# Sorting 200,000 edges in chunks of 1280 instead of 1152 in a graph layer on one core

## The diff under test

A chunk takes ten columns instead of nine, 1280 edges, and 126 runs instead of 120. A batch has 80 columns instead of 72; there are 20 batches instead of 22 and 160 scatters instead of 176. The sort's larger buffers reach further into `R`, so `UNDER` moves from 26 to 36: 14 instead of 24 rows of `R` are filled during the sort, 36 instead of 26 after it.

```diff
-JT = 9
+JT = 10
 CH = 8
 STREAMS = 2
 BATCH = JT * CH
...
-KP = 120
+KP = 126
...
-UNDER = 26
+UNDER = 36
```

## The computation

```python
support = x @ weight
msgs = edge_val[:, None] * support[edge_col]
agg = jax.ops.segment_sum(msgs, edge_row, num_segments=N_NODES)
return jax.nn.relu(agg + bias + x)
```

## Where the time went without the edit

| what | us |
|---|---|
| median of 3 runs | 2943.56 (2935.27 to 2948.46) |
| span of the profiled execution | 2939.4 |
| PE, DVE, ACT, POOL busy in the span | 2289.1, 1884.9, 1300.7, 2055.0 |
| sort: first scatter to the end of the last | 71.0 to 409.6 |

### Profiler output for the unedited kernel

The page is one execution under the profiler, slowest core; times in us unless marked ns, Lnnn a source line. Parts: engine busy times, 40 slices in busy tenths (PEclk is TensorE's granted clock), DMA queues, the critical chain, the costliest instruction groups (busy, mean ns, idle before and its releaser), DMA issues.

```text
span 2939.4 us, 44733 instructions
## 1 busy us (share of the span) xinstructions
PE 2289.1 (78%) x11688; PEld 1707.4 (58%) x11688; DVE 1884.9 (64%) x4491; ACT 1300.7 (44%) x2940; POOL 2055.0 (70%) x2007
## 2 busy tenths in 40 slices
PE   5677738877777887877978869778788665999997
PEld 4555525555554664655656546556466444888886
DVE  8888936655556658567586586766766637565422
ACT  4555206554543444534444435435444421555543
POOL 1676767777777777777777777777777773566653
PEclk8888758999978988998989889889899775999999
DMA  4321045444443444444444444444444346565552
GB/s 146 94 63 52 19 97 133 123 130 120 113 126 103 113 127 120 114 119 125 114 119 112 125 119 112 119 111 128 119 107 119 112 147 231 119 135 126 107 103 40
DMA packets 405672, 334.97 MB, mean 114 GB/s; under 512 B 252201, under 2 KB 348471, under 8 KB 405303
## 3 DMA queue, kind: packets, MB, share of 16 engines
q0 software_dynamic: 101824, 238.13, 29.6%
q10 hardware_dynamic: 233431, 41.78, 8.0%
q1 hardware_dynamic: 70176, 52.20, 6.3%
HBM read 273.05 MB, written 53.29 MB: 111 GB/s over the span
## 4 chain that ended last, share of the span: by engine, by line
POOL 45%; issue 16%; PE 14%; DMA 8%; DVE 2%; SPq 1%; ACT 0%; DVEq 0%; POOLq 0%
POOL rows L826 44%; DMA rows<-support,t_dst 6%; PE ps L1265 5%; PE ps L1253 5%; DMA out<-y_w,zt 1%; PE ps L1071 1%; PE ps L1238 1%; POOL out L868 1%; PE ps L1207 1%; SPq L686 1%; PE ps L1139 0%; PE ps L1147 0%; POOL routed L847 0%; DVE R L1872 0%; PE ps L1200 0%
## 5 line engine op out<-in xcount | busy, mean ns | idle before, releaser
L826 POOL DMA_INDIRECT rows<-support,t_dst x1576 | 1523.8, 967 | 484.4 <-issue 454.3
L1071 PE MATMUL ps<-rows,hot 128*128 x3248 | 914.6, 433 | 350.4 <-SPq L682 226.8
L1872 DVE TENSOR_TENSOR R<-R,ps 128x256 f32 x1624 | 682.3, 420 | 624.8 <-PE ps L1071 426.9
L1071 PEld LDWEIGHTS ps<-rows,hot 128*128 128x128 f32 x3248 | 670.0, 215 | 579.9 <-issue 487.8
L1422 ACT ACTIVATE hot<-is_low,t_w 128x128 f32<-128x128 bf16 x1624 | 690.9, 513 | 199.7 <-DVE is_low L1857 111.0
L804 POOL DMA_INDIRECT slots<-rec,st_pos x176 | 243.2, 1382 | 157.3 <-ACT rec L1335 72.1
L868 POOL DMA_INDIRECT out<-y_w,zt x105 | 166.7, 1588 | 165.7 <-DVE y_w L2256 80.5
L1265 PE MATMUL ps<-w_all,h_t 128*128 x840 | 196.2, 387 | 2.3 <-DVE y_w L2256 2.3
L1253 PE MATMUL ps<-zt_t,w_sel 128*128 128x256 f32 (+1 forms) x912 | 195.2, 368 | 1.8 <-issue 1.0
L1253 PEld LDWEIGHTS ps<-zt_t,w_sel 128*128 128x128 f32 x912 | 164.3, 193 | 22.7 <-issue 2.4
L1139 PE MATMUL ps<-xnT,w_sb 128*128 128x512 f32 (+1 forms) x416 | 175.3, 574 | 0.0
(11 more groups left out here) (320 smaller groups left out, 2809.9 us busy)
## 6 DMA issues: line engine op xcount, KB each, us to landing
rows<-support,t_dst POOLq DMA_INDIRECT x1576, 2.7
zt<-routed SPq DMA_DIRECT2D x48, 268.0 KB, 3.0
xa<-in_x ACTq DMA_DIRECT2D x23, 512.0 KB
xin<-in_x SPq DMA_DIRECT2D x16, 384.0 KB
support<-sup_sb ACTq DMA_DIRECT2D x16, 384.0 KB, 2.7
xf<-in_x ACTq DMA_DIRECT2D x12, 512.0 KB
resid<-fin ACTq DMA_DIRECT2D x12, 512.0 KB, 4.2
out<-work SPq DMA_DIRECT2D x12, 512.0 KB, 5.0
```

Source lines behind the costliest of these rows:

```text
L826: pool.indirect_dma_start(out=rows[:, (w + 1) % RINGW, :], out_offset=None, in_=support, in_offset=bass.IndirectOffsetOnAxis(ap=t_dst[:, w ...
L1071: last = pe.matmul(ps[q][:, t * D:(t + 1) * D], lhsT=hot[o][:, q * 2 + t, :], rhs=rows[:, ds(slot[q * 2 + t], 1), :].rearrange("p a d -> p ...
L1872: dve.tensor_tensor(out=there, in0=there, in1=ps[q][:, t * D:(t + 1) * D], op=ALU.add).then_inc(carried, 1)
```

## Measured

The kernel now needs 0.7% less time.

The changed kernel takes 2921.3 us (median of 4 runs, 2916.53 to 2929.71) against 2943.11 of the kernel before: ratio 0.993, 95% interval 0.9915 to 0.9945. The forecast was 2923.

A forecast was written before the change was run, and what follows sets the result against it. The prediction took POOL, issuing scatters, to bound the sort; its end moves from 409.6 to 389.1 us, the fills cost or gain nothing, so 2943.6 - 20.5 = 2923 us, with a range of 2910 to 2942.

The forecast's parts named there:

- POOL is the clock of the sort: Sort, all three stretches: POOL's scatters set the pace, 1.89 us each beside busy DVE, 1.42 alone; DVE's waits echo this.
- DVE's batch: DVE in the sort: a batch grows from 13.51 us by 1.6 to 15.1, by a slope of 0.53 ns an element.
- The sum: Whole sort: four stretches, 83.5 + 225.9 + 54.1 + 25.6, end it at 389.1 instead of 409.6 us, gaining 20.5.
- (a): Sort up to the start of batch 2: 80.3 us plus two grown batches, 83.5 us.
- (c): Sort from batch 16 to DVE's end: four batches instead of six, 54.1 us instead of 75.5.
- (d): Sort after DVE's end: POOL sends 18 scatters alone at 1.42 us, 25.6 us.
- (b): Sort from batch 2 to 16: 110 scatters at 1.92 us plus 14.7 us of waits, 225.9 us, before 222.6.
- the covered price: POOL's time per scatter beside a busy DVE: from 1.89 us to 1.90 to 1.95, taken as 1.92.
- The early fill: Rows of R filled during the sort, 14 instead of 24: gain taken as nothing, bounded by the longest landing wait, 4.8 us.
- The late fill: After the sort: landing 15.9 to 22.0 us, queue slips 6.1, PE starts 3 late; POOL's 32-slot ring covers it, cost nothing.
- Rival A: Sort, batch 2 to 16: DVE's growth comes in whole, 17.5 us a batch, gain 1 us, total 2942; chance 0.26.
- Rival D: Sort, batch 2 to 16: POOL keeps up, DVE's 15.4 us a batch is the clock; gain 31, total 2913; chance 0.07.

The follow-up runs named there:

- three buffers: Changed kernel with `rec` and `st_pos` threefold instead of twofold, ACT waiting for batch q - 3, and `UNDER` = 38: 2918.97 us, ratio 0.9917 (0.9891 to 0.9942).

## Review

### Why the prediction was right, step by step

*POOL is the clock of the sort.* Right, and shown three ways: 16 scatters put back on POOL alone, with the landings that they wait for, move the sort's end by 39 us; DVE freed of its waits moves it by 3; and DVE work added to the kernel before is mostly absorbed.

*Scatters of 126 rows cost what those of 120 cost; `piece` keeps its rate; landing.* Right: with `KP` = 126 alone the sort ended at 408.7. The term for the rows, 0 of at most 8 us, was 0.

*DVE's batch.* 15.1 us forecast, 15.13 measured; `piece` 5.6 and 5.61. The slope of two other instructions was good enough.

*The sum.* (a) 83.5 against 82.96. (c) 54.1 against 54.2. (d) 25.6 against 23.7. (b), batch 2 to 16, 225.9 against 230.1, and 228.4 in the second profile. It holds two errors against one another. In its own terms, the covered price is (230.1 - 6.8) / 109 = 2.05 us (1.98 in the second profile) and not 1.92, and the waits for `rec` and `st_pos` are 6.8 us (10.4) and not the 14.7 carried over. Behind this, a scatter's own time on POOL grew from 1.41 to 1.63 us in the mean (1.46 and 1.59 in the second profiles of the two kernels), where the sum had allowed 0.03, and the landing waits, which it carried over inside its terms, fell by 16 us. That the two come near to cancelling was not foreseen, and is luck.

The price goes with the instruction that a scatter meets, not with DVE's busy share alone: 1.89 was read where DVE was busy 74.95 of 75.50 us. By the timelines of POOL and DVE between batches 2 and 16, a scatter that starts beside `onehot` or `marks` took 1.94 us before (27 of 110) and takes 2.23 after (27 of 109), one beside `piece` 1.50 and 1.64, one beside `spread` 1.15 and 1.23; with DVE idle it takes 0.98 to 0.99, but 6 do so after and 14 did before. Late in the sort only 5 of 29 start beside `onehot` or `marks`, since the last two batches have no `onehot`.

*The early fill.* Mis-sized: I took nothing and held the gain under the longest landing wait, 4.8 us. `UNDER` = 36 alone gives 5 us (0.9981). The chunks by themselves give 16 us (2938.36 to 2922.67), where the sum has 20.5. The mechanism held, but that the total came within 2 us of the forecast is partly luck: a gain of some 5 us from the fill, taken as nothing, made up for some 5 that the chunks fell short. How the fill gives it stays open: it does hold up scatters in flight, since the longest landing wait of the sort (2.8 to 5.9 us) stands 8 to 15 us after the fill's issue in every profile that has an early fill, and is 1.9 us where there is none; but taking the fill away from the kernel with three buffers moved the sort's end by 0.3 us only.

*The late fill.* Right in size and cover: 22.0 us to land forecast, 22.3 measured, 6.1 us more of queue and 5.98, the first sums 2.2 us late where 3 was said, and no gap in the gathers. With 50 rows late the cover is gone, and with 38 (three buffers) no gather shows a gap, which puts its edge between the two.

*Rival A* (DVE's growth in whole, 17.5 us a batch) fell to 16.44 measured, and to 16.66 in the kernel before with DVE made longer. *Rival D* (15.4 a batch, sort's end near 379) took place on DVE with three buffers, and the sort did not end there, because POOL lags.

### What to carry to other kernels

When a slow issuer of small transfers ends a stage, count its instructions first: a larger unit pays though it gives the busiest engine more to do, as long as that engine has waits to absorb it. Read the issuer's price in the stretch in which it will be paid; it was 1.42 us alone, 1.80 to 1.89 beside a full VectorE late in the sort, and over 2 in its middle. The instruction of the other engine that a transfer's issue meets matters more than that engine's busy share. And a constant that is only carried along for space can bring a gain of its own, here some 5 us: time it alone before its gain is booked on the main edit.

### What the runs showed that was not expected

Moving a broadcast of 1.5 MB from early in the sort to late in it made the sort 7 us longer, and taking it away altogether shortened nothing (387.5 against 387.8), in one profile of each. Two profiles of one kernel differ by 4 us at the sort's end and by up to 7 us in the gathers' busy time (1523.8 and 1530.5 us), so a gain of 20 us can look like 11 in one pair of profiles.
